# Expert tiles in pairs of 256 rows with the expert weights stationary

**Profile.** The page is one execution under the profiler, slowest core; times in us unless marked ns, Lnnn a source line. Parts: engine busy times, 40 slices in busy tenths (PEclk is TensorE's granted clock), DMA queues, the critical chain, the costliest instruction groups (busy, mean ns, idle before and its releaser), DMA issues.

```text
span 241.7 us, 4938 instructions
## 1 busy us (share of the span) xinstructions
PE 215.9 (89%) x1402; PEld 180.7 (75%) x1402; DVE 136.1 (56%) x512; ACT 122.1 (51%) x255; POOL 84.6 (35%) x92
## 2 busy tenths in 40 slices
PE   0789998999989987899979999999999999999780
PEld 0677697586858786777758888888888888878480
DVE  3066979966683879387423653334444433437583
ACT  2137767758787344743524444554444445453053
POOL 8080800000027671777751333333333333333000
PEclk9999999999999988999997999999999999999997
DMA  6989970000001111423321111111121111001913
GB/s 130 231 269 387 322 205 0 3 1 0 3 7 50 47 55 38 103 62 101 100 74 40 56 45 46 44 45 48 44 56 58 46 44 44 24 22 41 322 51 143
DMA packets 19240, 20.56 MB, mean 85 GB/s; under 512 B 2912, under 2 KB 13152, under 8 KB 19216
## 3 DMA queue, kind: packets, MB, share of 16 engines
q1 hardware_dynamic: 15568, 14.06, 20.3%
q0 software_dynamic: 2528, 4.96, 6.6%
q10 hardware_dynamic: 1120, 1.25, 1.5%
HBM read 13.52 MB, written 6.73 MB: 84 GB/s over the span
## 4 chain that ended last, share of the span: by engine, by line
PE 62%; DVE 9%; DMA 9%; issue 6%; POOL 6%; ACT 4%; ACTq 1%; SPq 0%; DVEq 0%; POOLq 0%
PE bank L659 12%; PE bank L596 6%; PE bank L598 6%; PE bank L597 6%; PE bank L730 6%; PE bank L647 6%; POOL routed_rows L840 6%; PE bank L719 4%; DMA bq<-in_L_attn_bq 3%; PE bank L809 3%; PE bank L559 2%; DMA yab<-routed_results 2%; DMA routed_results<-xbo,xs 2%; PE bank L728 2%; ACT rows L476 2%
## 5 line engine op out<-in xcount | busy, mean ns | idle before, releaser
L847 POOL DMA_INDIRECT routed_results<-xbo,xs x39 | 37.7, 967 | 65.6 <-DVE xbo L1043 63.9
L840 POOL DMA_INDIRECT routed_rows<-rows,dest x32 | 31.3, 978 | 57.1 <-DVE dest L1110 48.6
L659 PE MATMUL bank<-ew,xbo 128*128 x312 | 42.1, 278 | 0.8 <-DVE xbo L1043 0.6
L436 ACT ACTIVATE qT<-bank 128x512 f32<-128x512 f32 x39 | 23.4, 599 | 35.8 <-PE bank L598 34.5
L659 PEld LDWEIGHTS bank<-ew,xbo 128*128 128x128 f32 x312 | 38.6, 194 | 2.4 <-issue 2.2
L596 PE MATMUL bank<-ew_high,xs_high 128*128 x78 | 37.4, 479 | 1.5 <-DVE xs_low L1030 0.8
L1030 DVE TENSOR_TENSOR xs_low<-bank,xs_high 128x128 fp32r<-128x128 f32 x39 | 11.4, 291 | 39.3 <-PE bank L598 32.3
L442 ACT COPY xbo<-bank 128x512 f32<-128x512 f32 x39 | 22.8, 585 | 20.0 <-PE bank L647 18.7
L598 PE MATMUL bank<-ew_high,xs_low 128*128 x78 | 31.1, 398 | 0.0
L597 PE MATMUL bank<-ew_low,xs_high 128*128 x78 | 30.9, 396 | 0.0
L1039 DVE TENSOR_TENSOR qT<-qT,bank 128x512 f32<-128x512 f32 x39 | 26.4, 679 | 5.1 <-PE bank L598 4.8
(11 more groups left out here) (174 smaller groups left out, 345.8 us busy)
## 6 DMA issues: line engine op xcount, KB each, us to landing
ew<-in_L_ffn_w SPq DMA_DIRECT2D x2, 2048.0 KB, 11.1
xs<-routed_rows SPq DMA_DIRECT2D x39, 65.0 KB, 1.9
x<-in_L_attn_x SPq DMA_DIRECT2D x4, 256.0 KB, 7.0
yab<-routed_results SPq DMA_DIRECT2D x2, 512.0 KB, 6.5
yab<-routed_results ACTq DMA_DIRECT2D x2, 512.0 KB, 7.0
out<-fin SPq DMA_DIRECT2D x4, 256.0 KB, 2.5
routed_results<-xbo,xs POOLq DMA_INDIRECT x39, 2.3
routed_rows<-fill SPq DMA_DIRECT2D x8, 65.0 KB
```

The source lines that it names most:

```text
L436: nc.scalar.activation(sil[:, i % 2, :], a_bank(i)[:, :], ACT.Silu).then_inc(s["sil_done"], 1)
L659: mm = nc.tensor.matmul(out_rows, hidT[:, b, f * P:(f + 1) * P], ew[2][:, bass.ds(wcol + f * D, D)], start=(f == 0), stop=(f == FC - 1))
L840: nc.gpsimd.indirect_dma_start(xs_dram[:, :], bass.IndirectOffsetOnAxis(dest[:, n, k:k + 1], 0), rows[:, n, k, :], None).then_inc(routed[c ...
L847: nc.gpsimd.indirect_dma_start(y_dram[:, :], bass.IndirectOffsetOnAxis(xs[:, u, D:D + 1].bitcast(I32), 0), ys[:, u % YS, :], None).then_in ...
```

**Starting point.**

- median of 3 runs: 243.83 us
- the profiled execution: 243.48 us, span 241.7 us
- TensorE (PE) busy: 215.9 us, 89% of the span
- VectorE (DVE) busy: 136.1 us, 56%
- ScalarE (ACT) busy: 122.1 us, 51%
- PE busy from 140 to 200 us: 60.0 us of 60
- DMA share from 140 to 160 us: 0.17, 48 GB/s

**Reference program.**

```python
# T = 2048 tokens, D = 128, F = 512, E = 8 experts, top 2
x = layernorm(x + attention_block(x))          # 16 heads of 8, elu + 1 features, dense ReLU layer 128 -> 512 -> 128
logits = x @ gate_w                            # [T, 8]
mult, sel = sparse_mixer_routing(logits)       # the two best experts and their multipliers
h = silu(einsum('th,ehf->etf', x, w1)) * einsum('th,ehf->etf', x, w3)
out = einsum('etf,efh,te->th', h, w2, w)       # w: multipliers at the chosen experts
x = layernorm(x + out)
```

**Change tried.** The first 8 tiles stay. The 31 late tiles become 12 pairs of 256 rows of one expert and 7 single tiles. In a pair the products with `w1` and `w3` have blocks of 128 columns of the weights stationary and the 256 rows moving, so the hidden values come out already transposed, and `turn_hidden` is left out for them. The stationary weights of a pair (high and low parts of both matrices, 1 MB) are copied by DMA within SBUF from the place of their expert into one of two fixed areas, in two halves (`stage`), on the queue that also loads the rows. The expert weights lie in a new order, with halves of 256 columns of `w1` and `w3` beside each other. The table for the late slots has more steps on VectorE, and the padding written behind each expert's rows is 256 rows instead of 128.

```diff
+PAIRS = 12
+SINGLES = TILES - 2 * PAIRS
+SLOTS = PAIRS + SINGLES - EARLY
+PW = 2 * P
...
+            def load_pair(k):
+                u = pair_unit(k) % UNROLL
+                sp.wait_ge(ys_out[u], pair_unit(k) // UNROLL * 16)
+                sp.wait_ge(ys_out[u + 1], pair_unit(k) // UNROLL * 16)
+                r = sp.value_load(row_of[0:1, EARLY + k:EARLY + k + 1], min_val=0, max_val=XS_ROWS - PW)
+                sp.dma_start(xs[:, u:u + 2, :],
+                             xs_dram[bass.ds(r, PW), :].rearrange("(k p) d -> p k d", p=P)).then_inc(xs_in[u], 16)
+
+            def stage(k, h):
+
+                if k >= 2:
+                    sp.wait_ge(s["pb_psum"], 2 * (k - 2) + h + 1)
+                r = sp.value_load(up_of[0:1, EARLY + k:EARLY + k + 1], min_val=0, max_val=(E - 1) * 2 * F)
+                for n, t in enumerate((ewh, ewl)):
+                    flat = t.rearrange("p a m f -> p (a m f)").bitcast(F32)
+                    sp.dma_start(staged[k % 2][h][:, n, :].bitcast(F32), flat[:, bass.ds(r + h * F, F)]).then_inc(
+                        staged_in[k % 2 * 2 + h], 16)
...
-            for i in range(UNROLL, TILES):
-                sp.wait_ge(ys_out[i % UNROLL], i // UNROLL * 16)
-                load_tile(i, i % UNROLL)
+            for k in range(2):
+                stage(k, 0)
+                stage(k, 1)
+            for k in range(2):
+                load_pair(k)
+            for k in range(PAIRS):
+                if k + 2 < PAIRS:
+                    stage(k + 2, 0)
+                    load_pair(k + 2)
+                    stage(k + 2, 1)
+            for i in range(EARLY, SINGLES):
+                u = unit(i) % UNROLL
+                sp.wait_ge(ys_out[u], unit(i) // UNROLL * 16)
+                load_tile(column_at(i), u)
...
+            def a_pair_xs(k):
+                act.wait_ge(s["pxs_psum"], k + 1)
+                nc.scalar.copy(pxh[:, k % 2, :], pair_turned).then_inc(s["pxsh_ready"], 1)
+
+            def a_pair_silu(k, h):
+                act.wait_ge(s["pa_psum"], 2 * k + h + 1)
+                nc.scalar.activation(psil[:, h, :], pair_a(h)[:, :], ACT.Silu).then_inc(s["psil_done"], 1)
...
+            def turn_pair(k):
+                u = pair_unit(k) % UNROLL
+                if k >= 1:
+                    pe.wait_ge(s["pxsl_ready"], k)
+                else:
+                    pe.wait_ge(s["xsl_ready"], EARLY)
+                pe.wait_ge(xs_in[u], pair_loads(k) * 16)
+                for t in range(2):
+                    mm = nc.tensor.transpose(bank[4][:, t * P:(t + 1) * P], xs[:, u + t, 0:D], ident)
+                mm.then_inc(s["pxs_psum"], 1)
+
+            def pair_product(acc, m, k, h, done):
+                for j in range(2):
+                    out = acc[:, j * PW:(j + 1) * PW]
+                    part = staged[k % 2][h]
+                    wh, wl = (part[:, n, m * PW + j * P:m * PW + (j + 1) * P] for n in range(2))
+                    nc.tensor.matmul(out, wh, pxh[:, k % 2, :], start=True, stop=False)
+                    nc.tensor.matmul(out, wh, pxl[:, k % 2, :], start=False, stop=False)
+                    mm = nc.tensor.matmul(out, wl, pxh[:, k % 2, :], start=False, stop=True)
+                mm.then_inc(s[done], 1)
+
+            def pair_up(k, h):
+
+                pe.wait_ge(s["pxsl_ready"], k + 1)
+                pe.wait_ge(staged_in[k % 2 * 2 + h], (k // 2 + 1) * 32)
+                if k >= 1:
+                    pe.wait_ge(s["phid_ready"], 2 * k - 1 + h)
+                else:
+                    pe.wait_ge(s["hid_ready"], EARLY - 1 + h)
+                pair_product(pair_a(h), 0, k, h, "pa_psum")
+                pair_product(pair_b(h), 1, k, h, "pb_psum")
+
+            def pair_down(k, wcol):
+                pe.wait_ge(s["phid_ready"], 2 * k + 2)
+                pe.wait_ge(s["ys_ready"], pair_unit(k))
+                for t in range(2):
+                    for f in range(FC):
+                        o = f * PW + t * P
+                        mm = nc.tensor.matmul(bank[7][:, t * P:(t + 1) * P], phid[:, k % 2, o:o + P],
+                                              ew2[:, bass.ds(wcol + f * D, D)], start=(f == 0), stop=(f == FC - 1))
+                mm.then_inc(s["po_psum"], 1)
...
             pe.wait_ge(s["table_ready"], 2)
-            cols[UNROLL] = column_of(UNROLL)
-            for i in range(UNROLL, TILES + 2):
-                if i < TILES:
-                    first(i, cols[i])
-                if i + 1 < TILES:
+            pcol = {0: column_of(EARLY)}
+            for k in range(PAIRS):
+                pair_up(k, 0)
+                if k == 0:
+                    turn_hidden(EARLY - 1)
+                    third(EARLY - 2, cols[EARLY - 2])
+                else:
+                    pair_down(k - 1, pcol[k - 1])
+                if k + 1 < PAIRS:
+                    turn_pair(k + 1)
+                    pcol[k + 1] = column_of(EARLY + k + 1)
+                else:
+                    turn_xs(EARLY)
+                    cols[EARLY] = column_of(column_at(EARLY))
+                    ups[EARLY] = up_of_slot(column_at(EARLY))
+                pair_up(k, 1)
+                if k == 0:
+                    third(EARLY - 1, cols[EARLY - 1])
+
+            for i in range(EARLY, SINGLES + 2):
+                if i < SINGLES:
+                    first(i, ups[i])
+                if i + 1 < SINGLES:
                     turn_xs(i + 1)
-                if i < TILES:
-                    second(i, cols[i])
-                if i <= TILES:
+                if i < SINGLES:
+                    second(i, ups[i])
+                if i == EARLY:
+                    pair_down(PAIRS - 1, pcol[PAIRS - 1])
+                elif i <= SINGLES:
                     turn_hidden(i - 1)
-                if i + 1 < TILES:
-                    cols[i + 1] = column_of(i + 1)
-                third(i - 2, cols[i - 2])
-
-            pe.wait_ge(s["sil_done"], TILES)
-            pe.wait_ge(s["hid_ready"], TILES)
+                if i + 1 < SINGLES:
+                    cols[i + 1] = column_of(column_at(i + 1))
+                    ups[i + 1] = up_of_slot(column_at(i + 1))
+                if i >= EARLY + 2:
+                    third(i - 2, cols[i - 2])
...
+            def v_pair_xs(k):
+                dve.wait_ge(s["pxsh_ready"], k + 1)
+                nc.vector.tensor_tensor(pxl[:, k % 2, :], pair_turned, pxh[:, k % 2, :].bitcast(F32),
+                                        ALU.subtract).then_inc(s["pxsl_ready"], 1)
+
+            def v_pair_gate(k, h):
+                dve.wait_ge(s["psil_done"], 2 * k + h + 1)
+                dve.wait_ge(s["pb_psum"], 2 * k + h + 1)
+                nc.vector.tensor_tensor(phid[:, k % 2, h * CW:(h + 1) * CW], psil[:, h, :], pair_b(h)[:, :],
+                                        ALU.mult).then_inc(s["phid_ready"], 1)
+
+            def v_pair_out(k):
+                u = pair_unit(k) % YS
+                dve.wait_ge(s["po_psum"], k + 1)
+                nc.vector.tensor_copy(ys[:, u:u + 2, :], pair_out.rearrange("p (k d) -> p k d", k=2)).then_inc(s["ys_ready"], 2)
...
+            for k in range(PAIRS):
+                v_pair_gate(k, 0)
+                if k == 0:
+                    v_out(EARLY - 2)
+                else:
+                    v_pair_out(k - 1)
+                if k + 1 < PAIRS:
+                    v_pair_xs(k + 1)
+                else:
+                    v_xs(EARLY)
+                v_pair_gate(k, 1)
+                if k == 0:
+                    v_out(EARLY - 1)
+                elif k == 1:
+                    thresholds()
+                elif k == 2:
+                    gaps()
```

More of the change, by code:

```diff
@@ L77 @@
     ("first", 6), ("hidden", 3), ("second", 5), ("second", 6), ("hidden", 4), ("first", 7), ("third", 3),
-    ("hidden", 5), ("hidden", 6), ("third", 4), ("second", 7), ("third", 5), ("rows", 8)]
+    ("hidden", 5), ("hidden", 6), ("third", 4), ("second", 7), ("third", 5), ("pair_rows", 0)]
 ACT_ORDER = [
@@ L90 @@
     ("silu", 3), ("rows", 5), ("hidden", 2), ("silu", 4), ("rows", 6), ("silu", 5), ("silu", 6), ("hidden", 3),
-    ("rows", 7), ("hidden", 4), ("silu", 7), ("hidden", 5), ("hidden", 6), ("rows", 8)]
+    ("rows", 7), ("hidden", 4), ("silu", 7), ("hidden", 5), ("hidden", 6), ("pair_rows", 0)]
 DVE_ORDER = [
@@ L103 @@
     ("gated", 5), ("rows", 7), ("gated", 6), ("result", 3), ("result", 4), ("gated", 7), ("result", 5),
-    ("rows", 8)]
+    ("pair_rows", 0)]
 POOL_ORDER = [("scatter", 0), ("scatter", 1), ("scatter", 2), ("scatter", 3)]
@@ L160, in build @@
         tile_e, tile_s = sb("tile_e", [P, TILES]), sb("tile_s", [P, TILES])
-        row_of, wcol_of = sb("row_of", [P, TILES], I32), sb("wcol_of", [P, TILES], I32)
+        row_of, wcol_of, up_of = (sb(n, [P, TILES], I32) for n in ("row_of", "wcol_of", "up_of"))
         more = sb("more", [P, E, NT])
         upto = sb("upto", [P, E, E])
```

(120 more changed lines are left out.)

110 lines of the change are left out of this document (83 added, 27 removed).

**Predicted.** TensorE was taken to set the pace from the ninth tile on; 9.6 us saved by twelve pairs, less 5 us of stall, left 4.6 us, less about 0.6 us for table and clock: 240 us, range 233 to 252.

**Effect.** Change in run time: +5.8%.

The changed kernel took 257.59 us, the median of 4 runs (255.78 to 259.27), against 243.64 us for the kernel before (242.28 to 244.1, 4 runs): a ratio of 1.0581, 95% interval 1.0497 to 1.0665. The profiled execution took 257.32 us, span 255.5 us. The ratios with an interval leave out the runs of a kernel that lie over 1.5% above its fastest; medians and ranges are of all runs.

The account below looks back on a forecast made before the run.

Parts of the forecast that it names:

- TensorE's time for a pair: In the late loop, a pair takes TensorE 4.9 us where two tiles took 5.7, without transposing the hidden tile.
- weight loads that 256 columns do not hide: In the pairs' up products, weight loads not hidden behind 256 columns would act like slow copies; slower by over 1%: 0.28.
- That the copies hide behind a pair's 4.9 us: In the late loop, 1 MB of weight copies per pair takes 3.0 us at 346 GB/s, hidden behind TensorE's work.
- the twelve pairs were to save 9.6 us: Over the late loop, twelve pairs at 4.9 us instead of two tiles at 5.7 us each save 9.6 us.
- The stall at the start: Ahead of the first pair's row load, 2 MB of queued copies take 6.1 us, 5 us counted as new stall.
- The longer table and the clock: The longer table for late slots and a clock that falls for longer cost about 0.6 us together.
- The strongest way to the other side: SBUF copies at half rate, 6 us a pair, queue sets pace, 12 us starting stall: 258 us; slower by over 1%: 0.28.

**Why the prediction was wrong.**

The forecast was 240 us, a gain of 4 us; the change cost 14 us (243.64 to 257.59).

**The main cause** is the in-order queue of SyncE. The copies of weights stand on it with the loads of rows, and each is issued behind the one ahead of it. Ahead of the first pair it issued eight copies, with four loads of a place from the table, from 126.28 to 135.56 us: 9.3 us, in which TensorE ran dry and waited 5.78 us. In the loop one row load and four copies took it 5.5 us a pair, and a pair took 5.5 us. With one copy in place of two, the first row load ahead of the copies, and the copies of the loop issued by ScalarE, with the same bytes and the same products, the kernel took 248.18 us (the median of 10 runs; the ratio of the medians is 1.020, the ratio with an interval 1.010, 1.005 to 1.014, where that of the change is 1.058). Of the 9.4 us between the two profiles, 7.2 lie between the first early row load and the third pair, and 1.8 in the ten pairs behind it. With one table load instead of two on TensorE for each early and single tile besides, it took 244.32 us, 1.004 times the kernel before by the medians. The ten pairs took 50.56 us there, where they took 55.39 us with that same edit and the copies left as they were. So the queue is shown as the cause at the start; for the pairs these profiles and the chain of waits say the same, but 1.8 us in one comparison and 4.8 in the other leave its size open.

**TensorE's time for a pair: right.** It was put at 4.9 us, from products of 256 columns at 0.12 us each, down products of 1.8 us and row transposes of 0.2 us. Wherever nothing waits a pair takes 4.88 us (three in a row, 142.30 to 156.94, in the kernel with the copies issued elsewhere and one table load less), and a product takes 0.12 us with a new block of weights for each. So weight loads that 256 columns do not hide, which the prediction named as a danger, were not seen at full clock.

**That the copies hide behind a pair's 4.9 us: this step failed.** They were priced by bytes, 1 MB at 346 GB/s, 3.0 us a pair, and the twelve pairs were to save 9.6 us. From the first late rows to the last down product 0.3 us were saved. In the changed kernel a copy of 256 KB landed in 2.3 to 2.5 us, and the DMA engines were busy 0.67 of the time from 180 to 200 us, so in the mean the bytes fitted. What did not fit was their issue, which the sum left out. The Trainium skill, "DMA: Bandwidth & Descriptors", section "Issuing engines are not separate DMA queues", says that issuing from several engines only saves the time on the sequencer, "which is usually small relative to the DMA itself"; here that time was what counted, 0.6 us for each copy and some 0.5 to 0.75 us for the place that two copies needed. Half as many copies, in another order and with those of the loop on another engine, took the loss from 14.0 us to 4.9 us by the medians.

**The stall at the start, put at 5 us: mis-sized, by the same step.** It was worked out from the bytes of the 2 MB behind which the rows stand. The row load was issued 9.3 us behind the first copy and landed 1.3 us faster than before, so the copies cost 8.0 us there. With half the bytes the row load still came 8.9 us after the first copy, against 9.3: it was not the bytes. With half the copies it came after 6.1 us.

**The longer table and the clock, put at 0.6 us together: mis-sized.** Already before the first copy SyncE was 5.3 us behind (126.28 against 120.95). 1.2 us of it stood at the first row load of the early tiles (95.48 against 94.30), which came between 93.56 and 96.56 us in the profiles of the changed kernel and its variants, at 93.61 and 93.77 in two that differ from it only behind that point, so that much is scatter. The other 4.1 us recur: from there to the first late transfer on SyncE's queue it was 29.6 to 30.9 us in all seven of these profiles, and 26.7 in the one of the kernel before. In the changed kernel the chain of waits runs there from the rows at which the padding is to be written (`padrow`) through its eight writes, and the first copy follows when the last has landed:

```profile
112.72 0.18 DVE padrow L1227
...
122.64 2.85 DMA routed_rows<-fill
```

The padding began 18.6 us behind the first row load, where it was 15.2 us before (109.45), and took 0.5 us longer. So 3.4 of the 4.1 us are there before it. VectorE's longer table, 6.9 us instead of 4.0, is not among them: its first step starts at 112.80 us, behind `padrow`. It can hold up only the early tiles on TensorE, and TensorE ran dry behind them all the same. The second table load on TensorE for each early tile, in the diff and in no term of the sum, is a small part for SyncE: without it the padding began 17.3 us behind the first row load in both profiles, with it after 17.5 to 18.6. TensorE itself came to the pairs 2.2 to 3.7 us sooner without it. The clock fell in both kernels: before, it was granted at 0.50 from 90 to 92 us, ahead of the first row load; in the changed kernel at 0.57 from 102 to 104 us, behind it, amid the early tiles. Which of these makes most of the 3.4 us no run shows.

**The strongest way to the other side in the prediction** named 258 us, close to what came. That the queue would set the pace was right. The reason was not, copies within SBUF at half the rate, 6 us a pair, so the closeness of the number is luck: a copy of 256 KB landed in 2.3 to 2.5 us, with four of them in a pair's 5.5 us. Halving their bytes did take the kernel to 251.84 us (ratio 1.042), 0.38 us a pair in the loop, so the bytes have a share, through later rows and slower loads of places; but the start of the pairs hardly moved.

**Where the rest of the gain went.** With the copies out of the way and one table load less, the medians are level with the kernel before (244.32 and 243.29 us). In that profile the ten pairs from the third on took 50.56 us, 6.2 us less than 20 tiles before (56.72), though not the 48.8 us of TensorE's own time. The start gave it back: from the first early row load to the third pair it took 48.41 us, where the same way to the fifth late tile took 42.35. The first late rows came 33.2 us after that load (30.4 before), and the first two pairs took 15.2 us instead of 9.8, with waits of 2.23 us for weights and 1.64 us for rows, and products of 0.21 us at the lower clock (0.66 granted from 135 to 140 us). Between the pairs of the variants with copies of 512 KB a loop of waits remains: the store of results, the free buffer, the row load. The stores took 2.7 us in the median in that profile, against 2.3 before, and in the kernel with one copy in place of two single ones on the chain took 4.72 and 5.52 us. This loop is seen in the chain of waits and was not taken away by a run.

**What to carry to other kernels.**

Count a DMA twice, once by its bytes and once by the time that the issuing engine needs for it and for the register that it takes its place from; on a queue that works in order, every item delays those behind it, and the short load that the next step waits for belongs ahead of the bulk copies. When a change adds a value that an engine must load from a table, find where that engine has no queued work to hide it. And where large copies run beside small stores that give buffers free, look at how long the slowest of the stores take to land, not only at the share of the DMA engines or at a median.

**What the runs showed of the hardware.**

- A load of a place from the table and its use cost SyncE about 0.5 to 0.75 us (0.31 to 0.54 us for the load, 0.15 us behind it, and gaps), as much as issuing a copy of 256 KB (0.50 to 0.53 us, and 0.6 us to the next).
- The eight padding writes took SyncE 9.0 us for 130 KB each, and 8.5 us for 65 KB each before, with a place loaded for each: their number counts, and hardly their bytes.
- A store of 128 rows landed in 2.3 us in the median beside light traffic and in 2.5 us amid copies of 512 KB, but two of the latter took 4.72 and 5.52 us, where the DMA engines carried 232 GB/s in the mean.
- In the changed kernel, after the wait of 5.78 us for rows, TensorE's clock was granted at 0.50 from 135 to 140 us, its lower level of 1.2 GHz, and the first products of 256 columns took 0.21 us instead of 0.12 (2.4 GHz) until about 144.8 us.
